# A state-space block and two experts on one core: z blocks between the first tiles, softplus one slot earlier, exponents moved out of the slots of the silu activations

## The chip, the cores and the metric

The kernel runs on one core of a Trainium2 chip. Its time is the device time in microseconds (us) of one launch. The kernel before takes 1415.49 us, the median of three runs (1415.41 to 1416.42).

## The reference

The input is 16 sequences of 256 tokens with 256 channels, in float32. The reference is a state-space (Mamba-2) block with a residual, then a block of two experts with a residual; cut to what matters:

```python
x = u
proj = einsum('bld,ed->ble', layernorm(x), W_in)         # 4352 conv rows, 256 z, 32 decay rates
xBC, z, A_log = split(proj); z = z + z_bias
A = -softplus(A_log)                                     # one rate per token and head
xBC = silu(conv_b + causal depthwise conv of xBC, 4 taps)
X, B, C = split(xBC)                                     # 32 heads of 8 channels, 64 states
# per head, in chunks of 128 tokens, cs = cumsum(A):
Y = (C @ B.T * exp(cs_l - cs_s) [s <= l]) @ X            # within a chunk
Y += exp(cs) * C @ state_of_the_chunk_before + D * X
y = rmsnorm(Y * silu(z)) * rms_w
x = x + layernorm(y @ W_out.T)
h = layernorm(x)
x = x + layernorm(expert_0(h) if its gate is larger else expert_1(h))
```

## The kernel before

Eight passes of 512 tokens (two sequences) run through the state-space block, one after the other; a second block of code then runs the experts. Within a pass the work is cut into 34 tiles of 128 projected channels: 2 tiles of x and 32 tiles of B and C. A pass has 32 slots. Slots 0 and 1 each take one x tile and one tile of B or C, every other slot one tile of B or C. TensorE (PE) makes a tile as six matmuls of 512 columns (`project`, L491), into one of two PSUM banks by turns. ScalarE (ACT) writes the newest convolution tap (`newest_tap`, L789), VectorE (DVE) adds the three older ones (`taps`, L1189). A tile can be started only when the last tap of the tile two before is done, since both use one bank.

The attention-like part runs over heads, one per slot, 11 slots behind the tiles; so the slots 0 to 10 of a pass finish the heads of the pass before. Each head needs a decay matrix: PE makes its exponents (`decay_exponents`, L581) in the one bank `p_d`, ACT takes the exponential (`decays`, L827), GpSimd (POOL) masks it (L957), and DVE multiplies it with the scores (`mix`, L1195), which PE makes for two heads at a time (`scores`, L595). Every fourth slot PE sums four heads (`mix_quad`, L611). The table LEAD says how many slots ahead of its mix a head's exponent stands: one exponent in most slots, two in slots 7, 15, 23 and 31, none in slots 1, 9, 17 and 25. An exponent that is not the last of its slot is "early" (`early_heads`), the last is "late" (`late_heads`); ACT takes a slot's late exponential at the start of its next slot (`last_heads`).

Eight slots are an octet of tiles. When an octet's tiles are complete, ACT applies silu to them in the next two slots whose number modulo 8 is 1 and 2 (`silu_pairs`, L798). Silu, exponential and logarithm stand in different activation tables here, so that the program has ACT_TABLE_LOADs between them. PE then makes transposes of B (L632), chunk states (L648), their transposes and the products with C (L669), through two shared PSUM banks `p_t` that jobs take by turns in a list fixed in advance (`slot_jobs`).

The z projection and the decay rates are four more jobs, ZA0 to ZA3, one for each 128 tokens (`project_za`, L491 with p_t); DVE copies them out (`take_za`). From the rates come softplus (`abs_a` on DVE, two activations in `softplus` on ACT, `softplus_sum` on DVE), the cumulative sums on PE (`cumsums`, L532, at the end of slot 4), their split into three parts on DVE (L1161 to L1169), and a round trip through DRAM by SyncE (SP) that spreads them over the rows that the exponents of the next 32 heads read (L425 to L455). At the end of slot 31 the normalised input of the next pass is transposed by PE (`norm_transposes`, L503) and split into two parts by DVE (`take_norm`, L1119 and L1121); all projections of the next pass read those.

Every engine runs its instructions in the order in which the code below issues them. Nothing is reordered by a scheduler; each engine has its own `one_pass`, and the order of lines in these functions is the order of the program.

Of the kernel before, what the change touches and what calls it, by code (L numbers as in the profile page):

```python
# [41 lines left out]
def za_blocks(n):  # L42

    return {0: (0,), 1: (1, 2), 2: (3,)}.get(n, ())
# [7 lines left out]
def slot_jobs(n, first):  # L52
    jobs = ["XH0+", "XH1+"] if n == SLOTS - 1 else []
    jobs += [f"ZA{c}" for c in za_blocks(n)]
# [46 lines left out]
LEAD = [3, 2, 2, 2, 2, 2, 2, 3]  # L101
# [65 lines left out]
def mamba_block(nc, w_hi, w_lo, u_in, xh_hi, xh_lo, w_up, w_down, u, w_tiles, w_za, z_bias, conv_w, conv_b, d_skip, rms_w, w_out, mats, pick, marks, cs_dram, x1_dram):  # L167


    with ExitStack() as ctx:  # L170
# [316 lines left out]
        def _(pe):  # L487
# [206 lines left out]
            def heads_and_octets(n, i):  # L694

                for head in early_heads(n, i):
                    decay_exponents(*head)
# [5 lines left out]
                if i < PAIRS:  # L703
                    for c in za_blocks(n):
                        project_za(i, c)
# [14 lines left out]
            def one_pass(i):  # L720
                first = i == 0
                for n in range(SLOTS):
                    quad = quad_at(n, i)
                    if quad:
                        mix_quad(*quad)
                    if n == SLOTS - 1:
                        norm_transposes(i + 1, i)
                    if n < XT:
                        project(i, 2 * n)
                    project(i, seq(n))  # L730
# [19 lines left out]
            for n in range(LAG + 2):  # L750
                quad = quad_at(n, PAIRS)
                if quad:
                    mix_quad(*quad)
                heads_and_octets(n, PAIRS)
# [13 lines left out]
        def _(act):  # L768
# [113 lines left out]
            def one_pass(i):  # L882
                first = i == 0
                for n in range(SLOTS):
                    for head in last_heads(n, i):
                        decays(*head)
                    take_octet(n, i)
# [11 lines left out]
                    for head in early_heads(n, i):  # L899
                        decays(*head)  # L900
# [8 lines left out]
                    if n == 3:  # L909
                        softplus(i)  # L910
# [145 lines left out]
        def _(dve):  # L1056
# [200 lines left out]
            def takes(n, i):  # L1257
                for c in za_blocks(n - 1):
                    take_za(i, c)
                take_octet(n, i)  # L1260
# [13 lines left out]
            def one_pass(i):  # L1274
                first = i == 0
                for n in range(SLOTS):
                    now = heads_at(n, i)
                    if n == 0 and now:
                        mix(*now)
                    takes(n, i)  # L1280
                    m = seq(n)
                    if n < XT:
                        if m > 1:
                            taps(i, m - 2, 0)
                        elif not first:
                            taps(i - 1, TILES - 1, 0)
                        taps(i, m - 1, 2)
                        taps(i, m - 1, 1)
                    taps(i, m - 1, 0)
                    if n == SLOTS - 1:  # L1290
                        mix(*now)
                        take_norm(i)
                    taps(i, m, 2)
                    if 0 < n < SLOTS - 1 and now:
                        mix(*now)
                    taps(i, m, 1)
                    if n == 3:
                        abs_a(i)
                    if n == 4:
# [503 lines left out]
```

## Time and profile before

| | |
|---|---|
| Median of three runs | 1415.49 us |
| The profiled execution | 1416.54 us |
| Its span, from the first to the last instruction | 1414.8 us |
| Mean granted clock of PE | 0.940 of full |
| PE busy | 1186.7 us, 84% of the span |
| DVE busy | 1039.0 us, 73% |
| ACT busy | 779.3 us, 55% |
| POOL busy | 483.1 us, 34% |

The profile counts an engine as busy while an instruction of its own runs. In a timeline each row gives the start in us from the start of the span, the time it took, engine, line, operation, what is written and read, and in brackets how long the engine had stood idle before it and which instruction ended the wait. Rows of equal instructions that follow each other are merged into one (x4 is four of them). PEclk is the clock that PE was granted: 1.00 is 2.4 GHz, 0.50 is 1.2 GHz. A line number is that of the kernel before.

### The profile page before, as it was taken

How to read it: one execution, taken by the hardware profiler on the slowest of the kernel's cores; microseconds unless marked ns; L12 is line 12 of the kernel's file. 1: busy time of each engine (PE TensorE's matmuls, PEld its weight loads, DVE VectorE, ACT ScalarE, POOL GpSimd, SP SyncE). 2: the span in 40 equal slices, each digit the busy share in tenths (PEclk: the TensorE clock that was granted, in tenths of full speed). 3: DMA queues.
4: the chain of work that ended last, by engine and by line, in shares of the span. 5: the costliest groups of instructions: out<-in, count | busy, mean ns of one | idle time of the engine just before them, and what ended most of it. 6: DMA issues, size and time to landing. Idle time of an engine off the chain costs nothing. (4 is left out here: it accounts for less than half of the span.)

```text
span 1414.8 us, 26508 instructions
## 1 busy us (share of the span) xinstructions
PE 1186.7 (84%) x10328; PEld 912.0 (64%) x10328; DVE 1039.0 (73%) x1927; ACT 779.3 (55%) x1158; POOL 483.1 (34%) x553
## 2 busy tenths in 40 slices
PE   2789879978987898799879987998799865999995
PEld 2566656656665666567656665676567544999995
DVE  6778868867886788678867887788778853657754
ACT  3475466655665565556556655665566642445452
POOL 2033113512251225122512151316031612675775
PEclk8899999998999899999999998999899976999998
DMA  7000000100010001000100010001000021121211
GB/s 213 8 2 3 16 8 17 32 1 8 17 32 1 9 17 32 1 8 17 32 1 8 17 32 1 8 17 32 1 8 16 17 90 55 41 65 45 81 40 45
DMA packets 33707, 38.65 MB, mean 27 GB/s; under 512 B 2708, under 2 KB 32180, under 8 KB 33072
## 3 DMA queue, kind: packets, MB, share of 16 engines
q1 hardware_dynamic: 33152, 35.92, 8.3%
q0 software_dynamic: 432, 1.05, 0.4%
q8 instruction: 82, 1.34, 0.4%
q14 instruction: 41, 0.34, 0.1%
HBM read 28.83 MB, written 9.18 MB: 27 GB/s over the span
## 5 line engine op out<-in xcount | busy, mean ns | idle before, releaser
L1189 DVE SCALAR_TENSOR_TENSOR bc<-p_proj,cw,bc 128x510 f32<-128x510 f32 (+2 forms) x768 | 561.4, 739 | 194.6 <-ACT bc L789 189.0
L957 POOL TENSOR_SCALAR_AFFINE_SELECT decay<-decay 128x512 f32<-128x512 f32 x256 | 163.0, 637 | 804.5 <-ACT decay L827 804.3
L789 ACT ACTIVATE bc<-p_proj,cb,cw 128x512 f32<-128x512 f32 x256 | 199.0, 777 | 361.1 <-PE p_proj L491 360.5
L491 PE MATMUL p_proj<-xh_hi,w_hi 128*128 128x512 f32 x544 | 248.7, 457 | 55.7 <-DVE bc L1189 34.2
L491 PE MATMUL p_proj<-xh_hi,w_lo 128*128 128x512 f32 x544 | 221.1, 406 | 0.0
L491 PE MATMUL p_proj<-xh_lo,w_hi 128*128 128x512 f32 x544 | 220.9, 406 | 0.0
L1195 DVE TENSOR_TENSOR decay<-p_g,decay 128x512 f32<-128x512 f32 x256 | 174.1, 681 | 34.2 <-PE p_g L595 33.8
L491 PEld LDWEIGHTS p_proj<-xh_hi,w_hi 128*128 128x128 f32 x544 | 106.9, 197 | 112.1 <-DVE bc L1189 49.1
L827 ACT ACTIVATE decay<-p_d 128x512 f32<-128x512 f32 x256 | 152.1, 594 | 37.6 <-PE p_d L581 37.2
L595 PE MATMUL p_g<-bc 64*128 64x128 f32 x2048 | 155.8, 290 | 16.9 <-DVE decay L1195 16.6
L595 PEld LDWEIGHTS p_g<-bc 64*128 64x128 f32 x2048 | 132.0, 194 | 54.3 <-issue 48.4
L581 PE MATMUL p_d<-d_mov,d_stat 46*128 46x128 bf16 x1024 | 102.3, 221 | 61.7 <-ACT decay L827 61.6
L581 PEld LDWEIGHTS p_d<-d_mov,d_stat 46*128 46x128 bf16 x1024 | 60.8, 95 | 130.9 <-ACT decay L827 77.0
L798 ACT ACTIVATE bc<-bc 128x1024 f32<-128x1024 f32 x128 | 128.0, 1049 | 2.2 <-DVE bc L1189 1.9
L491 PEld LDWEIGHTS p_proj<-xh_hi,w_lo 128*128 128x128 f32 x544 | 106.6, 196 | 25.6
L491 PEld LDWEIGHTS p_proj<-xh_lo,w_hi 128*128 128x128 f32 x544 | 108.4, 199 | 12.9
L611 PE MATMUL p_y<-decay,x_pad 128*32 128x128 f32 x2048 | 75.1, 291 | 2.7 <-DVE decay L1195 2.7
L1684 DVE TENSOR_TENSOR h_lo<-hid,h_hi 128x512 fp32r<-128x512 f32 x64 | 48.7, 761 | 37.9 <-ACT h_hi L1576 37.8
L1485 PE MATMUL p_dn<-w_hi,h_hi 128*128 128x256 f32 x256 | 73.2, 286 | 0.0
L1485 PE MATMUL p_dn<-w_hi,h_lo 128*128 128x256 f32 x256 | 72.6, 284 | 0.0
L1485 PE MATMUL p_dn<-w_lo,h_hi 128*128 128x256 f32 x256 | 72.4, 283 | 0.0
L1485 PE MATMUL p_up<-xh_hi,w_hi 128*128 128x512 f32 x128 | 54.0, 422 | 13.7 <-DVEq L1739 13.7
(160 smaller groups left out, 2004.4 us busy)
## 6 DMA issues: line engine op xcount, KB each, us to landing
x_in<-u SPq DMA_DIRECT2D x9, 512.0 KB, 3.9
bc<-w_tiles SPq DMA_DIRECT2D x4, 1088.0 KB, 11.5
z_raw<-u SPq DMA_DIRECT2D x8, 512.0 KB, 4.1
x_dram<-u_norm SPq DMA_DIRECT2D x8, 512.0 KB, 3.0
x_in<-x_dram SPq DMA_DIRECT2D x8, 512.0 KB, 3.9
x_res<-x_dram SPq DMA_DIRECT2D x8, 512.0 KB, 4.7
out<-y SPq DMA_DIRECT2D x8, 512.0 KB, 3.0
d_mov<-cs_dram SPq DMA_DIRECT2D x64, 12.0 KB
```

What stands on the lines that cost most here:

```text
L491: r = nc.tensor.matmul(out, x, y, start=(k == 0 and m == 0), stop=(last and m == 2))
L581: r = nc.tensor.matmul(p_d[:, c * P:(c + 1) * P], d_stat[rows, q, c * P:(c + 1) * P], d_mov[rows, q % 2, k // 2, c * P:(c + 1) * P], start ...
L595: r = nc.tensor.matmul(p_g[e][:, c * P:(c + 1) * P], bc[rows, tb, c * P:(c + 1) * P], bc[rows, tb + 1, c * P:(c + 1) * P], start=True, sto ...
L611: r = nc.tensor.matmul(p_y[32 * k:32 * (k + 1), c * P:(c + 1) * P], x_pad[:, at:at + 32], decay[:, (QUAD * t + k) % NL, c * P:(c + 1) * P] ...
L789: nc.scalar.activation(dst, p_proj[m % 2][:], ACT.Identity, bias=cb[:, m:m + 1], scale=cw[:, m, TAPS - 1:TAPS]).then_inc(s_tap3, 1)
L798: nc.scalar.activation(v, v, ACT.Silu).then_inc(s_silu, 1)
L827: nc.scalar.activation(decay[:, g % NL], p_d[:], ACT.Exp).then_inc(s_exp, 1)
L957: pool.affine_select(out=v, in_=v, compare_op=ALU.is_ge, fill=0.0, base=0, pattern=[[0, NBC], [1, P]], channel_multiplier=-1).then_inc(s_m ...
L1189: nc.vector.scalar_tensor_tensor(out=d3[:, :, shift:], in0=src[:, :, :SEQ - shift], scalar=cw[:, m, w:w + 1], in1=d3[:, :, shift:], op0=AL ...
L1195: nc.vector.tensor_tensor(decay[:, g % NL], p_g[g % 2][:], decay[:, g % NL], ALU.mult).then_inc(s_m, 1)
L1485: r = nc.tensor.matmul(out_, x, y, start=(first and m == 0), stop=(last and m == 2))
L1684: nc.vector.tensor_tensor(h_lo[:, m], hid[:, m % 2], h_hi[:, m].bitcast(F32), ALU.subtract).then_inc(f_hlo, 1)
```

## The change

Six things move, and no computation is added or taken out. The four z jobs stand in slots 0 and 1, one behind each of the four tiles; before, they stood in slots 0, 1, 1 and 2. Softplus moves from the end of ACT's slot 3 to its start, its first step on DVE to the start of slot 2, and its sum from the end of DVE's slot 4 to the end of slot 3. LEAD is 4 and 3 in its first two places, so that two exponents stand in slots 7, 0 (and 15, 16, and so on) and none in slots 1 and 2. In slots 0, 8, 16 and 24 the early exponent stands ahead of the tile, behind the sum of four heads. In slot 31 the transposes stand behind the tile, and on DVE the split of the transposed input stands ahead of the mix. In slot 0 DVE finishes the tile of slot 31 ahead of its mix.

```diff
 def za_blocks(n):
-    return {0: (0,), 1: (1, 2), 2: (3,)}.get(n, ())
+    return {0: (0, 1), 1: (2, 3)}.get(n, ())
...
-LEAD = [3, 2, 2, 2, 2, 2, 2, 3]
+LEAD = [4, 3, 2, 2, 2, 2, 2, 3]
...
             def heads_and_octets(n, i):
-                for head in early_heads(n, i):
-                    decay_exponents(*head)
+                if n % QH:
+                    for head in early_heads(n, i):
+                        decay_exponents(*head)
...
                 if i < PAIRS:
-                    for c in za_blocks(n):
+                    for c in za_blocks(n)[1:]:
                         project_za(i, c)
...
                     if quad:
                         mix_quad(*quad)
+                    if n % QH == 0:
+                        for head in early_heads(n, i):
+                            decay_exponents(*head)
+                    if n < XT:
+                        project(i, 2 * n)
+                        project_za(i, 2 * n)
+                    project(i, seq(n))
                     if n == SLOTS - 1:
                         norm_transposes(i + 1, i)
-                    if n < XT:
-                        project(i, 2 * n)
-                    project(i, seq(n))
                     heads_and_octets(n, i)
...
             # ScalarE
-                    for head in last_heads(n, i):
+                    for head in last_heads(n, i) + (early_heads(n, i) if n % QH == 0 else []):
                         decays(*head)
+                    if n == 3:
+                        softplus(i)
                     take_octet(n, i)
...
-                    for head in early_heads(n, i):
+                    for head in early_heads(n, i) if n % QH else []:
                         decays(*head)
...
-                    if n == 3:
-                        softplus(i)
...
             # VectorE
             def takes(n, i):
                 for c in za_blocks(n - 1):
                     take_za(i, c)
+                if n == 2:
+                    abs_a(i)
...
+                    if n == 0 and not first:
+                        taps(i - 1, TILES - 1, 0)
                     if n == 0 and now:
                         mix(*now)
...
                     if n == SLOTS - 1:
-                        mix(*now)
                         take_norm(i)
                     taps(i, m, 2)
-                    if 0 < n < SLOTS - 1 and now:
+                    if n and now:
                         mix(*now)
                     taps(i, m, 1)
                     if n == 3:
-                        abs_a(i)
-                    if n == 4:
                         softplus_sum(i)
```

The first place is ACT in slots 2 to 4 of a pass: the second silu pair, softplus (a_abs) and the newest taps (bc from p_proj). Before:

```order
L798 ACTIVATE bc<-bc 128x1024 x2
L827 ACT_TABLE_LOAD
L827 ACTIVATE decay<-p_d 128x512
L830 ACTIVATE b_tok<-p_t1 128x512
L789 ACTIVATE bc<-p_proj1,cb,cw 128x512
L817 ACTIVATE a_abs<-a_abs 128x128
L820 ACT_TABLE_LOAD
L820 ACTIVATE a_abs<-a_abs 128x128
L827 ACT_TABLE_LOAD
L827 ACTIVATE decay<-p_d 128x512
L830 ACTIVATE b_tok<-p_t0 128x512
L789 ACTIVATE bc<-p_proj0,cb,cw 128x512
```

The same place now:

```order
L805 ACTIVATE bc<-bc 128x1024 x2
L824 ACT_TABLE_LOAD
L824 ACTIVATE a_abs<-a_abs 128x128
L827 ACT_TABLE_LOAD
L827 ACTIVATE a_abs<-a_abs 128x128
L837 ACTIVATE b_tok<-p_t1 128x512
L796 ACTIVATE bc<-p_proj1,cb,cw 128x512
L834 ACT_TABLE_LOAD
L834 ACTIVATE decay<-p_d 128x512
L837 ACTIVATE b_tok<-p_t0 128x512
L796 ACTIVATE bc<-p_proj0,cb,cw 128x512
```

Softplus now stands ahead of the newest tap of slot 3 instead of ahead of that of slot 4; one exponential is gone from here, and the number of table loads is three in both.

The second place is ACT in slots 18 to 20, behind the second silu pair of an octet (z_silu is the silu of z). Before:

```order
L798 ACTIVATE bc<-bc 128x1024 x2
L811 ACTIVATE z_silu<-z_raw 128x1024
L827 ACT_TABLE_LOAD
L827 ACTIVATE decay<-p_d 128x512
L830 ACTIVATE b_tok<-p_t0 128x512
L789 ACTIVATE bc<-p_proj1,cb,cw 128x512
L827 ACTIVATE decay<-p_d 128x512
L830 ACTIVATE b_tok<-p_t1 128x512
L789 ACTIVATE bc<-p_proj0,cb,cw 128x512
```

The same place now:

```order
L805 ACTIVATE bc<-bc 128x1024 x2
L818 ACTIVATE z_silu<-z_raw 128x1024
L837 ACTIVATE b_tok<-p_t0 128x512
L796 ACTIVATE bc<-p_proj1,cb,cw 128x512
L834 ACT_TABLE_LOAD
L834 ACTIVATE decay<-p_d 128x512
L837 ACTIVATE b_tok<-p_t1 128x512
L796 ACTIVATE bc<-p_proj0,cb,cw 128x512
```

The table load and its exponential now stand behind the copy and the newest tap of slot 19, and one exponential has left the place.

The third place is DVE at the end of a pass, in slots 31 and 0: the taps (bc, xT), the mix (decay) and the split of the next pass's input (xh_hi, xh_lo). Before:

```order
L1206 TENSOR_TENSOR y_off<-p_t1,e_off 128x256
L1189 SCALAR_TENSOR_TENSOR bc<-p_proj0,cw,bc 128x2x253
L1195 TENSOR_TENSOR decay<-p_g0,decay 128x512
L1119 CAST xh_hi<-p_t0 128x512
L1121 TENSOR_TENSOR xh_lo<-p_t0,xh_hi 128x512
L1119 CAST xh_hi<-p_t1 128x512
L1121 TENSOR_TENSOR xh_lo<-p_t1,xh_hi 128x512
L1189 SCALAR_TENSOR_TENSOR bc<-p_proj1,cw,bc 128x2x255
L1189 SCALAR_TENSOR_TENSOR bc<-p_proj1,cw,bc 128x2x254
L1195 TENSOR_TENSOR decay<-p_g1,decay 128x512
L1189 SCALAR_TENSOR_TENSOR bc<-p_proj1,cw,bc 128x2x253
L1189 SCALAR_TENSOR_TENSOR xT<-p_proj0,cw,xT 128x2x255
```

The same place now:

```order
L1213 TENSOR_TENSOR y_off<-p_t0,e_off 128x256
L1196 SCALAR_TENSOR_TENSOR bc<-p_proj0,cw,bc 128x2x253
L1126 CAST xh_hi<-p_t1 128x512
L1128 TENSOR_TENSOR xh_lo<-p_t1,xh_hi 128x512
L1126 CAST xh_hi<-p_t0 128x512
L1128 TENSOR_TENSOR xh_lo<-p_t0,xh_hi 128x512
L1196 SCALAR_TENSOR_TENSOR bc<-p_proj1,cw,bc 128x2x255
L1202 TENSOR_TENSOR decay<-p_g0,decay 128x512
L1196 SCALAR_TENSOR_TENSOR bc<-p_proj1,cw,bc 128x2x254
L1196 SCALAR_TENSOR_TENSOR bc<-p_proj1,cw,bc 128x2x253
L1202 TENSOR_TENSOR decay<-p_g1,decay 128x512
L1196 SCALAR_TENSOR_TENSOR xT<-p_proj0,cw,xT 128x2x255
```

The split no longer stands behind the mix of slot 31, and the last tap of slot 31 (128x2x253) no longer behind the mix of slot 0.

## Rows read from the trace of the kernel before

**Rows 1.** Busy time by engine in one pass; columns: window, length, engines, PEclk, DMA.

```profile
480.00:620.00 140.00, 120.35 (x1116) 88.50 (x1116) 109.36 (x194) 82.42 (x123) 41.63 (x53) 0.95 0.05 15
```

**Rows 2.** PE's timeline from slot 31 of one pass to slot 8 of the next.

```profile
564.83 0.65 PE L503 MATMUL p_t<-mats_sb,u_norm 128*128 128x128 f32 x4 [1.21 <-DVE y_off L1206]
...
574.32 0.50 PE L491 MATMUL p_proj<-xh_hi,w_hi 128*128 128x512 f32 x1 [1.72 <-DVE bc L1189]
...
575.90 0.39 PE L581 MATMUL p_d<-d_mov,d_stat 46*128 46x128 bf16 x4
576.23 0.40 PE L491 MATMUL p_t<-za_hi,xh_hi 128*128 128x288 f32 x1
...
577.12 0.40 PE L491 MATMUL p_proj<-xh_hi,w_hi 128*128 128x512 f32 x1
...
581.14 1.16 PE L595 MATMUL p_g<-bc 64*128 64x128 f32 x16
...
597.48 0.60 PE L581 MATMUL p_d<-d_mov,d_stat 46*128 46x128 bf16 x4 [3.68 <-ACT decay L827]
...
600.96 1.89 PE L532 MATMUL p_t<-mats_sb,sp 128*32 128x128 f32 x8 [1.82 <-DVE sp L1152]
602.78 0.80 PE L491 MATMUL p_proj<-xh_hi,w_hi 128*128 128x512 f32 x1
...
605.64 1.74 PE L595 MATMUL p_g<-bc 64*128 64x128 f32 x16
...
614.91 1.08 PE L611 MATMUL p_y<-decay,x_pad 128*32 128x128 f32 x32
```

**Rows 3.** ACT's timeline around softplus in the same pass.

```profile
593.59 0.31 ACT L817 ACTIVATE a_abs<-a_abs 128x128 f32<-128x128 f32 x1 [2.27 <-DVE a_abs L1144]
593.91 1.28 ACT L820 ACT_TABLE_LOAD   x1
...
597.80 0.78 ACT L789 ACTIVATE bc<-p_proj,cb,cw 128x512 f32<-128x512 f32 x1
```

**Rows 4.** DVE's timeline in the same stretch.

```profile
568.25 0.69 DVE L1195 TENSOR_TENSOR decay<-p_g,decay 128x512 f32<-128x512 f32 x1 [2.82 <-PE p_g L595]
...
593.27 0.28 DVE L1144 SCALAR_TENSOR_TENSOR a_abs<-a_log 128x128 f32<-128x128 f32 x1
...
600.53 0.28 DVE L1152 SCALAR_TENSOR_TENSOR sp<-a_log,a_abs 128x128 f32<-128x128 f32 x1
602.88 0.68 DVE L1161 CAST cs_parts<-p_t 32x512 bf16<-32x512 f32 x1 [2.07 <-PE p_t L532]
```

**Rows 5.** The costliest groups: operation, count, busy us, mean ns of one, idle before.

```profile
L1189 DVE SCALAR_TENSOR_TENSOR bc<-p_proj,cw,bc 128x510 f32<-128x510 f32 (+2 forms) x768 | 561.4, 739 | 194.6 <-ACT bc L789 189.0
...
L827 ACT ACTIVATE decay<-p_d 128x512 f32<-128x512 f32 x256 | 152.1, 594 | 37.6 <-PE p_d L581 37.2
L798 ACT ACTIVATE bc<-bc 128x1024 f32<-128x1024 f32 x128 | 128.0, 1049 | 2.2 <-DVE bc L1189 1.9
```

**Rows 6.** Busy time in five us of slots 4 and 5, as in rows 1.

```profile
600.00:605.00 5.00, 4.04 (x13) 3.07 (x14) 2.83 (x6) 0.00 (x0) 0.00 (x0) 0.50 0.01 3
```

**Rows 7.** PE's timeline in slots 11, 19 to 20 and 27 of one pass.

```profile
489.21 0.39 PE L581 MATMUL p_d<-d_mov,d_stat 46*128 46x128 bf16 x4 [1.17 <-ACT decay L827]
...
520.28 0.39 PE L581 MATMUL p_d<-d_mov,d_stat 46*128 46x128 bf16 x4 [1.77 <-ACT decay L827]
...
521.35 1.81 PE L611 MATMUL p_y<-decay,x_pad 128*32 128x128 f32 x32
...
525.53 0.39 PE L581 MATMUL p_d<-d_mov,d_stat 46*128 46x128 bf16 x4
...
551.14 0.39 PE L581 MATMUL p_d<-d_mov,d_stat 46*128 46x128 bf16 x4 [0.44 <-ACT decay L827]
```

**Rows 8.** PE's timeline in slot 4 of the first pass.

```profile
51.42 1.89 PE L532 MATMUL p_t<-mats_sb,sp 128*32 128x128 f32 x8 [4.69 <-DVE sp L1152]
```

**Rows 9.** SP's timeline: the last loads for the exponents of slot 8.

```profile
609.51 0.60 SPq L455 DMA_DIRECT2D d_mov<-cs_dram  x2
```

More of the change, by code:

```diff
@@ L52, in slot_jobs @@
 def slot_jobs(n, first):
-    jobs = ["XH0+", "XH1+"] if n == SLOTS - 1 else []
-    jobs += [f"ZA{c}" for c in za_blocks(n)]
+    jobs = ["XH0+", "XH1+"] if n == SLOTS - 1 else [f"ZA{c}" for c in za_blocks(n)]
     q, v, tag = octet_of(n)
@@ L753, in _ @@
                     mix_quad(*quad)
+                if n % QH == 0:
+                    for head in early_heads(n, PAIRS):
+                        decay_exponents(*head)
                 heads_and_octets(n, PAIRS)
@@ L1282, in one_pass @@
                     if n < XT:
-                        if m > 1:
+                        if n:
                             taps(i, m - 2, 0)
-                        elif not first:
-                            taps(i - 1, TILES - 1, 0)
                         taps(i, m - 1, 2)
```

## The prediction

> **What bounds the kernel now.** I read the busy shares first, then who waits for whom, then the timelines of the three engines through one pass, then the same stretches by clock. No engine is full: in a window as long as a pass PE is busy for 120.35 of 140 us and DVE for 109.36 [rows 1]. The loss is in PE's waits, since PE's queue holds the next tiles behind whatever waits. They sit in few places. Where one pass goes over into the next PE waits 1.21 us for a bank and 1.72 us for the last tap of slot 31 [rows 2], while DVE stands 2.82 us on a mix, with the split of the next input queued behind it [rows 4]. Around softplus PE waits 3.68 us for one exponential and 1.82 us for the softplus sum [rows 2]. After that its clock is at 0.50, the lower of its two levels, 1.2 GHz [rows 6]: the tile of slot 5 takes 2.86 us (602.78 to 605.64) where a tile takes 1.58 (574.32 to 575.90) [rows 2]. In the slots behind each silu pair it waits 1.17, 1.77 and 0.44 us for an exponential that ACT can take only after silu and a table load [rows 7]. The second of these waits too is followed by a slow stretch: 4.18 us (521.35 to 525.53) for a quad of mixes and a tile [rows 7] that take 1.08 and 1.58 elsewhere [rows 2].
>
> **The change, first part: from slot 31 to slot 8.** I replay the stretch of rows 2, with the durations of this trace: tile 1.58, exponent 0.33 (575.90 to 576.23), z block 0.89 (576.23 to 577.12), scores 1.1, quad 1.0 [rows 2]; tap 0.74, exponential 0.59, a silu 1.05 [rows 5]; table load 1.28 [rows 3].
>
> The tile of slot 31 no longer stands behind the transposes and can begin at 562.97 (564.83 less the wait of 1.21 and the 0.65 of the first transposes). The transposes follow, and DVE's split, which no longer waits for the mix, runs beside PE's scores and exponents and is done at about 568.1. PE reaches the tile of slot 0 that needs it at 568.4, then a z block. The last tap of slot 31, now ahead of the mix of slot 0, ends at 570.7. So PE's second tile of slot 0 begins near 570.95, where it began at 574.32 [rows 2]: 3.4 us are won, with one z block and one exponent already done. The z blocks then fill PE between the tiles while ACT and DVE work on the taps; DVE has two to copy at a time and holds the tile of slot 1 until 576.6. ACT comes to silu at 579, ends the second pair at 585.1, and goes into softplus: load, exponential, load, logarithm, 3.2 us, to 588.25. DVE's first step of softplus is long done by then (582.1, before 593.27 [rows 4]). Then follow a copy, the tap of slot 3 (to 589.5), a third load and the exponential of slot 3, to 591.35.
>
> This is where a stall stays. PE has done its slot 4 tile at 588.8 and waits with the next exponent until 591.4: 2.6 us in place of 3.68. What goes is the second wait: the sum is formed at 591.7 at the end of DVE's slot 3, so the cumulative sums run at once behind the chunk states, and the tile of slot 5 starts at 593.4 instead of 602.78: 9.4 us. In slot 6 PE waits 0.65 us for a tap that DVE makes behind the split of the sums, and 0.4 for a copy. The quad of slot 8 begins at 605.0, where it stood at 614.91 [rows 2]: 9.9 us.
>
> From this I take 2 us for the clock. A wait of 1.77 us was followed by the lower level [rows 7], so 2.6 us will be too. The price lies between 1.6 us (4.18 less 1.08 and 1.58 [rows 2, 7]) and 2.2 us (1.28 on a tile, and half of the 1.82 us that the cumulative sums took from 600.96 to 602.78 [rows 2]). That leaves 7.9 us for each of seven passes, 55 us. The Trainium skill speaks against the change at this place: "TensorE: Matmul & The Clock Gate", section "HAM oscillation", tells of a kernel whose one wait per round of its loop put the clock down in every round. By that rule the 2 us are paid in each of the seven passes; without it they are not, and the time is that of the first rival. The trace's slow stretches, of which rows 6 and 7 show two, fit it.
>
> In the first pass there are no earlier heads and the wait for the softplus sum is 4.69 us [rows 8]. Some of it goes, since ACT has no silu before softplus there. Its bounds are 0 and those 4.69; I take 4, near the upper one, because the sum is due a slot earlier and nothing is queued ahead of it.
>
> **Second part: the octets.** Each pass has three more silu pairs. With no exponent in their two slots, PE's next one has no earlier exponential to wait for, so 1.17, 1.77 and 0.44 us go [rows 7], and with the second the slow stretch (1.6 us as above): 5.0 us in a pass. The exponent that left stands at the head of slots 8, 16 and 24 now, 0.33 us of PE there instead of here, so it costs nothing in sum. On ACT the copy and the tap come ahead of the table load, so the tap of slots 11, 19 and 27 is earlier by about 1.9 us (1.28 and 0.59), and DVE, which waited for it, follows. Eight passes: 40 us.
>
> **Costed at nothing.** The exponent at the head of a slot waits for the exponential before it (0.59), which ACT takes while PE sums four heads (1.08); if that cover were gone it would cost up to 0.6 us each time. In slot 8 it also needs the loads from DRAM, a tile earlier than before. SP issued the last of them, by 610.11, 7.2 us after DVE began the split at 602.88 [rows 4, 9]. In the replay the split begins at 594.45, so they are issued by 601.7, and needed at 606.0. No row shows their landing; before, they were used without a wait at about 617.5 (the quad at 614.91, 1.0, and a tile [rows 2]), 7.4 us after issue, so the wait now lies between 0 and 3.1 us; I take 0. ACT's table loads stay three around softplus. The load of the logarithm's table starts 0.01 us after the exponential of 0.31 us that began at 593.59 [rows 3]. The Trainium skill, "ScalarE: Activation LUTs", section "What ACT_TABLE_LOAD costs", counts a drain of about 1.38 us to each load on top of 1.28. By that, three loads would put the end of the exponential of slot 3 4.1 us later and bring the first part down to some 4 us. The trace disagrees: the load starts at once, and I give no chance to it.
>
> **Sum.** 55 + 4 + 40 = 99 us. The profiled execution took 1416.54 us (span 1414.8 and 1.74 around it), 1.05 above the median of the runs. 1416.5 less 99 is 1317.5, less 1.05 is 1316.
>
> **Rivals.**
> - *The clock stays up* in slots 4 to 6. The other waits of this part (1.21, 1.72) were not followed by a slow stretch. Then the first part gives 9.9 a pass: 69 + 4 + 40 = 113, or 1302 us.
> - *Softplus only moves.* ACT has silu, three table loads and two copies in a row, and if the tap of slot 3 is late enough to stop PE as before, with both waits, only the 3.4 us of slots 31 and 0 are won: 24 + 4 + 40 = 68, or 1347 us. For it speaks that ACT has no gap there; against it, that sum and cumulative sums come a slot sooner.
> - *DVE takes the octets' gain.* It is busy for 109 of 140 us [rows 1], and where PE comes earlier it may meet taps that are not done. If the three octet terms shrink to 1 us a pass, 55 + 4 + 8 = 67: 1348 us. Against it speaks that DVE itself waits for ACT's taps, 189.0 us in all [rows 5].
> - *The exponent at the head of the slot stops PE* (slower). Four exponents follow each other through the one bank in slots 7 and 0 of each octet, and PE has the tile queued behind the third. If each of the 32 heads of a slot waited as long as the longest exponent in these rows, 3.68 us [rows 2], that is 118 us: 1434 us. It decides from 3.1 us each (99 by 32). Against it stands the quad's 1.0 us of cover.
>
> **How the numbers follow.** Forecast 0.50, the clock stays up 0.18, softplus moves 0.16, DVE takes the octets 0.12, the head of the slot 0.04. A range from 1298 to 1356 us holds the first four with some us of play (the DRAM loads could add up to 22); what is left out is about 0.12. A measurement of this kernel tells a change from none at about 0.2%, or 2.8 us. Faster 0.95, the same 0.01, slower 0.04.
>
> **What would show it.** In the profile after: PE's tile of slot 0 directly behind a z block with no wait of over 0.5 us; the wait for the softplus sum gone from the list of waits; one wait of 2 to 3 us for an exponential in slot 4 of each pass, with a stretch at 0.5 behind it (none: the first rival); the waits of slots 11, 19 and 27 gone, with the clock at 1.00 in slots 20 and 21. A pass shorter by 8 us or less would prove me wrong, and so would a new wait of over 1 us at the head of slots 8, 16 or 24.

## The result, and the profile after

The changed kernel takes 1307.34 us (median of four runs, 1306.51 to 1308.12) against 1415.94 for the kernel before (median of four, 1415.41 to 1416.42): a ratio of 0.9233 with a 95% interval of 0.9217 to 0.9249, so 7.7% faster. The forecast was 1316 us, in a range of 1298 to 1356. The profiled execution took 1308.07 us (span 1306.3), 108.5 less than that of before, at a mean granted clock of 0.968 (before 0.940).

The page of the changed kernel, busy us and share of the span by engine:

```profile
PE 1148.9 (88%) x10328; PEld 894.4 (68%) x10328; DVE 1036.1 (79%) x1927; ACT 781.5 (60%) x1158; POOL 482.6 (37%) x553
```

The instructions are as many as before; what went is waiting. A pass now takes 125.65 us (139.96 before). In a window of the same 140 us as in [rows 1] PE is now busy for 129.72 us instead of 120.35 and DVE for 121.20 instead of 109.36 (columns as there):

```profile
480.00:620.00 140.00, 129.72 (x1251) 96.39 (x1249) 121.20 (x220) 89.53 (x134) 48.66 (x62) 0.99 0.05 15
```

A good ruler through the passes is the quad of mixes (the sum of four heads), since one stands at the head of every fourth slot. The table gives the time from one quad's start to the next, in us, in a pass from the middle, and the sum of the differences over the whole execution (eight passes; the stretches from slot 28 to slot 8 seven times).

| slots | before | after | difference | over the execution | forecast |
|---|---|---|---|---|---|
| up to the first quad of slot 16 | 89.87 | 85.97 | 3.90 | 3.9 | 4 |
| 28 to 0 | 16.57 | 14.80 | 1.77 | 12.4 | |
| 0 to 4 | 22.50 | 19.67 | 2.83 | 19.9 | |
| 4 to 8 | 23.77 | 18.38 or 18.70 | 5.39 or 5.07 | 36.0 | 28 to 8 together: 55 |
| 8 to 12 | 15.35 | 14.14 | 1.21 | 8.5 | |
| 12 to 16 | 14.91 | 14.92 | 0 | 0 | |
| 16 to 20 | 16.15 | 14.56 | 1.59 | 13.1 | |
| 20 to 24 | 16.46 (14.89 once, 15.23 in the first pass) | 14.89 (13.77 in the first) | 1.57 | 10.9 | |
| 24 to 28 | 14.25 | 13.96 | 0.29 | 2.3 | 8 to 28 together: 40 |
| all else | | | | 1.5 | 0 |
| sum | | | | 108.5 | 99 |

From slot 31 to slot 8 PE's timeline now reads as follows (start, duration, instruction, in brackets the idle time before it and what ended it), against [rows 2]:

```profile
513.01 1.09 PE L668 MATMUL p_t<-bc,states 128*64 128x128 f32 x16
...
515.53 1.03 PE L502 MATMUL p_t<-mats_sb,u_norm 128*128 128x128 f32 x8
...
517.94 1.08 PE L610 MATMUL p_y<-decay,x_pad 128*32 128x128 f32 x32
...
521.89 0.50 PE L490 MATMUL p_proj<-xh_hi,w_hi 128*128 128x512 f32 x1 [0.16 <-DVE bc L1196]
...
526.57 0.40 PE L490 MATMUL p_t<-za_hi,xh_hi 128*128 128x288 f32 x1 [0.21 <-DVE a_log L1147]
...
533.67 0.63 PE L631 MATMUL p_t<-mats_sb,bc 128*128 128x128 f32 x4 [0.88 <-ACT bc L805]
...
537.63 1.08 PE L610 MATMUL p_y<-decay,x_pad 128*32 128x128 f32 x32
...
542.45 0.39 PE L580 MATMUL p_d<-d_mov,d_stat 46*128 46x128 bf16 x4 [2.15 <-ACT decay L834]
...
543.85 1.91 PE L531 MATMUL p_t<-mats_sb,sp 128*32 128x128 f32 x8
...
547.61 1.16 PE L594 MATMUL p_g<-bc 64*128 64x128 f32 x16
...
556.33 1.08 PE L610 MATMUL p_y<-decay,x_pad 128*32 128x128 f32 x32
```

The waits of 1.21 and 1.72 us are gone: the transposes (L502) come without one, and the second tile of slot 0 waits 0.16 us. The exponent of slot 4 waits 2.15 us in place of 3.68. The cumulative sums (L531) follow with no wait where there were 1.82 us. A wait that the stretch did not show before stands at L631, 0.88 us for a silu.

ACT around softplus, against [rows 3], shows the three table loads of the replay, with the copy and the newest tap of slot 3 ahead of the third:

```profile
536.11 1.28 ACT L824 ACT_TABLE_LOAD   x1
537.40 0.31 ACT L824 ACTIVATE a_abs<-a_abs 128x128 f32<-128x128 f32 x1
537.73 1.28 ACT L827 ACT_TABLE_LOAD   x1
539.02 0.31 ACT L827 ACTIVATE a_abs<-a_abs 128x128 f32<-128x128 f32 x1
...
539.72 0.77 ACT L796 ACTIVATE bc<-p_proj,cb,cw 128x512 f32<-128x512 f32 x1
540.51 1.28 ACT L834 ACT_TABLE_LOAD   x1
541.80 0.60 ACT L834 ACTIVATE decay<-p_d 128x512 f32<-128x512 f32 x1
```

DVE, against [rows 4], splits the next input behind a tap, with no wait; it forms the sum (L1159) between two taps of slot 3, and waits only for the newest tap that ACT makes behind softplus:

```profile
515.77 0.73 DVE L1196 SCALAR_TENSOR_TENSOR bc<-p_proj,cw,bc 128x506 f32<-128x506 f32 x1
516.42 0.68 DVE L1126 CAST xh_hi<-p_t 128x512 fp32r<-128x512 f32 x1
...
540.52 0.75 DVE L1196 SCALAR_TENSOR_TENSOR bc<-p_proj,cw,bc 128x510 f32<-128x510 f32 x1 [3.51 <-ACT bc L796]
...
542.44 0.28 DVE L1159 SCALAR_TENSOR_TENSOR sp<-a_log,a_abs 128x128 f32<-128x128 f32 x1
...
545.81 0.68 DVE L1168 CAST cs_parts<-p_t 32x512 bf16<-32x512 f32 x1 [0.22 <-PE p_t L531]
```

In slots 16 to 20, against the middle of [rows 7], the exponent at 473.17 waits for nothing; small waits for a mix and for a silu are left:

```profile
459.71 1.08 PE L610 MATMUL p_y<-decay,x_pad 128*32 128x128 f32 x32
...
465.11 1.16 PE L594 MATMUL p_g<-bc 64*128 64x128 f32 x16 [0.48 <-DVE decay L1202]
...
469.79 0.63 PE L631 MATMUL p_t<-mats_sb,bc 128*128 128x128 f32 x4 [0.50 <-ACT bc L805]
...
473.17 0.39 PE L580 MATMUL p_d<-d_mov,d_stat 46*128 46x128 bf16 x4
...
474.28 1.08 PE L610 MATMUL p_y<-decay,x_pad 128*32 128x128 f32 x32
```

### The profile page after: what moved, and what is told of

It reads as the page before. It is cut to its first block and busy times, and to the rows that moved or that the text cites. A ratio compares the mean times of both kernels' runs of the same rounds, so it can differ in the third digit from the quotient of the medians.

```text
span 1306.3 us, 26508 instructions
## 1 busy us (share of the span) xinstructions
PE 1148.9 (88%) x10328; PEld 894.4 (68%) x10328; DVE 1036.1 (79%) x1927; ACT 781.5 (60%) x1158; POOL 482.6 (37%) x553
## 5 line engine op out<-in xcount | busy, mean ns | idle before, releaser
L490 PE MATMUL p_proj<-xh_hi,w_hi 128*128 128x512 f32 x544 | 243.3, 447 | 32.0 <-DVE bc L1196 21.1
L490 PE MATMUL p_proj<-xh_hi,w_lo 128*128 128x512 f32 x544 | 217.4, 400 | 0.0
L490 PE MATMUL p_proj<-xh_lo,w_hi 128*128 128x512 f32 x544 | 216.9, 399 | 0.0
L594 PE MATMUL p_g<-bc 64*128 64x128 f32 x2048 | 152.2, 286 | 16.8 <-DVE decay L1202 16.5
L594 PEld LDWEIGHTS p_g<-bc 64*128 64x128 f32 x2048 | 128.5, 189 | 52.3 <-issue 48.6
L490 PEld LDWEIGHTS p_proj<-xh_hi,w_hi 128*128 128x128 f32 x544 | 103.9, 191 | 79.6 <-DVE bc L1196 32.7
L580 PE MATMUL p_d<-d_mov,d_stat 46*128 46x128 bf16 x1024 | 100.2, 218 | 21.6 <-ACT decay L834 21.3
L490 PEld LDWEIGHTS p_proj<-xh_lo,w_hi 128*128 128x128 f32 x544 | 105.0, 193 | 12.6
L610 PE MATMUL p_y<-decay,x_pad 128*32 128x128 f32 x2048 | 70.0, 278 | 2.7 <-DVE decay L1202 2.7
```

Source lines behind the costliest of these rows:

```text
L490: r = nc.tensor.matmul(out, x, y, start=(k == 0 and m == 0), stop=(last and m == 2))
L580: r = nc.tensor.matmul(p_d[:, c * P:(c + 1) * P], d_stat[rows, q, c * P:(c + 1) * P], d_mov[rows, q % 2, k // 2, c * P:(c + 1) * P], start ...
L594: r = nc.tensor.matmul(p_g[e][:, c * P:(c + 1) * P], bc[rows, tb, c * P:(c + 1) * P], bc[rows, tb + 1, c * P:(c + 1) * P], start=True, sto ...
L610: r = nc.tensor.matmul(p_y[32 * k:32 * (k + 1), c * P:(c + 1) * P], x_pad[:, at:at + 32], decay[:, (QUAD * t + k) % NL, c * P:(c + 1) * P] ...
```

## The experiments

Three questions were open. Is each part worth what its own waits were, or does one part carry the rest? Did the z blocks bring anything? And why did the fall of the clock, charged with 14 us, cost next to nothing? In each experiment the theory is that a part is worth the waits that it takes out; the rival is that another engine, or another part, would have given that time anyway. Diffs are against the changed kernel unless they say otherwise; ratios are to the kernel before.

**The exponents put back (e_lead_back).** The order of the exponents is that of before; z blocks, softplus and the end of a pass stay as changed.

```diff
-LEAD = [4, 3, 2, 2, 2, 2, 2, 3]
+LEAD = [3, 2, 2, 2, 2, 2, 2, 3]
...
-                if n % QH:
-                    for head in early_heads(n, i):
-                        decay_exponents(*head)
+                for head in early_heads(n, i):
+                    decay_exponents(*head)
...
-                    if n % QH == 0:
-                        for head in early_heads(n, i):
-                            decay_exponents(*head)
```

> The changed kernel, with the exponents alone put back to their old slots and places (LEAD of before). Theory 1, that the waits behind silu come from the exponents in its slots: the stretches from slot 8 to slot 28 lose again what they gained, 1.2, 3.2 and 0.3 us a pass (clock at half in slot 20 included), in eight passes 37 us, and the exponent of slot 2 comes back behind the table load of softplus, some 0.6 us more in seven passes, 4 us: 1348 us, with PE waits of over 1 us for an exponential in slots 11 and 19. Theory 2, that the octets are faster because PE as a whole meets tiles earlier and not because of the exponents: under 1 us a pass is lost, 1307 to 1315 us.

Measured: 1341.55 us (1339.85 to 1344.04), ratio 0.9469 (0.9445 to 0.9493), 34.2 us above the changed kernel. The wait of the exponents is back in its sum, 50.1 us where the changed kernel has 21.3, and 8 to 12, 16 to 20 and 24 to 28 take 15.35, 16.15 and 14.25 us in most passes, as before. From 20 to 24 the kernel before was slow in seven of eight passes; here four are (16.44, 16.16 and 15.74 us, and the first pass with 14.99 at a clock of 0.90, where the changed kernel's takes 13.77 at 1.00). The other four take 14.88 or 14.89 us, though PE waits as long at the end of the stretch before as in [rows 7]:

```profile
493.24 0.40 PE L580 MATMUL p_d<-d_mov,d_stat 46*128 46x128 bf16 x4 [1.77 <-ACT decay L827]
```

In two passes the clock also fell in slots 12 to 16 (16.38 and 16.07 us instead of 14.9, at 0.90 and 0.92), behind the wait of 1.17 us in slot 11. In the kernel before the same wait was not followed by a slow stretch. The exponents are worth their waits, and the rival falls. The slots 4 to 8 are shorter here than in the changed kernel, 17.53 against 18.38 us, since PE's wait in slot 4 is 1.30 us and not 2.15. Slots 0 to 4 are longer, 21.02 against 19.67, with a wait of 1.17 us for an exponential there.

**Softplus put back (e_softplus_back).** All three steps stand where they stood; the z blocks stay.

```diff
# ScalarE, slot 3
-                    if n == 3:
-                        softplus(i)
                     take_octet(n, i)
...
                             silu_z(i)
+                    if n == 3:
+                        softplus(i)
...
# VectorE
-                if n == 2:
-                    abs_a(i)
...
                     if n == 3:
+                        abs_a(i)
+                    if n == 4:
                         softplus_sum(i)
```

> The changed kernel, with the three steps of softplus alone put back (first step at the end of DVE's slot 3, activations at the end of ACT's slot 3, sum at the end of DVE's slot 4); the z blocks stay in slots 0 and 1. Theory 1, that the place of softplus made the two waits around slot 4: the stretch from slot 4 to slot 8 goes from 18.4 back to about 23.8 us, 5.4 us in seven passes and 3 in the first: 1348 us, with a PE wait of 1 to 2 us for the sum and the clock at half behind it. Theory 2, that z blocks that are done a slot sooner are what shortens it, since softplus may start sooner: little is lost, 1307 to 1318 us.

Measured: 1339.37 us (1337.56 to 1340.43), ratio 0.9452 (0.9425 to 0.9479), 32.0 us above the changed kernel. The difference lies in the slots of softplus: 4 to 8 takes 22.3 to 22.8 us, 28.9 us more in seven passes, and the first quad of the first pass comes 3.7 us later. Both waits of [rows 2] in slots 4 and 5 are back, 5.40 us together where they were 5.50, on PE in that stretch:

```profile
553.20 1.08 PE L610 MATMUL p_y<-decay,x_pad 128*32 128x128 f32 x32
559.01 0.39 PE L580 MATMUL p_d<-d_mov,d_stat 46*128 46x128 bf16 x4 [3.14 <-ACT decay L834]
...
562.49 1.89 PE L531 MATMUL p_t<-mats_sb,sp 128*32 128x128 f32 x8 [2.26 <-DVE sp L1159]
```

Against the 2.15 us left in the changed kernel the waits are 3.25 us of some 4.1 in a pass. The clock of the stretch is 0.85 in all seven passes, where the changed kernel has 1.00 in four and 0.91 in three; I put the remaining 0.9 us to that. So the move of softplus is worth its two waits and some of the clock, and the rival "softplus only moves" is out.

**The end of a pass put back (e_edge_back).** On PE the transposes stand ahead of the tile of slot 31 again; on DVE the mix stands ahead of the split, and in slot 0 ahead of the last tap.

```diff
+                    if n == SLOTS - 1:
+                        norm_transposes(i + 1, i)
                     if n < XT:
                         project(i, 2 * n)
                         project_za(i, 2 * n)
                     project(i, seq(n))
-                    if n == SLOTS - 1:
-                        norm_transposes(i + 1, i)
...
# VectorE
-                    if n == 0 and not first:
-                        taps(i - 1, TILES - 1, 0)
                     if n == 0 and now:
                         mix(*now)
...
                     if n == SLOTS - 1:
+                        mix(*now)
                         take_norm(i)
...
```

> The changed kernel, with the order at the end of a pass alone put back: the transposes ahead of the tile of slot 31, the split behind the mix, the last tap of slot 31 behind the mix of slot 0. Theory 1, that this order makes the 1.77 us from slot 28 to slot 0 and most of the 2.8 us from slot 0 to slot 4: 3.4 us in seven passes, 1331 us. Theory 2, that only the wait for the bank (1.2 us) is worth something and the z block between the tiles of slot 0 hides the rest: 8 us, 1316 us.

Measured: 1333.31 us (1331.92 to 1335.46), ratio 0.9411 (0.9388 to 0.9433), 26.0 us above: 16.58 us from 28 to 0 and 21.30 from 0 to 4, 1.78 and 1.63 us more than in the changed kernel, in each of seven passes. DVE's wait for the mix is back (33.1 us in all, the longest 3.3; 8.5 in the changed kernel).

**The z blocks put back as well (e_z_softplus_back).** This kernel differs from e_softplus_back in the z blocks alone.

```diff
# against e_softplus_back
-    return {0: (0, 1), 1: (2, 3)}.get(n, ())
+    return {0: (0,), 1: (1, 2), 2: (3,)}.get(n, ())
...
-                    for c in za_blocks(n)[1:]:
+                    for c in za_blocks(n):
...
                         project(i, 2 * n)
-                        project_za(i, 2 * n)
```

> The changed kernel with softplus put back as in e_softplus_back (1339.4 us) and the z blocks as well, in slots 0, 1, 1 and 2. Theory 1, that the z blocks between the tiles only allow softplus to be earlier and are worth nothing by themselves: the stretch from slot 0 to slot 4 stays at 19.6 us, 1339 to 1341 us. Theory 2, that they fill PE while taps are made: one block of 0.9 us a pass comes back as a wait, and slot 2 or 3 is late by it, 6 us in seven passes, 1345 us.

Measured: 1339.79 us (1337.57 to 1347.73), ratio 0.9459 (0.9422 to 0.9497), where e_softplus_back has 0.9452. 0 to 4 takes 19.66 us in both. By themselves the z blocks bring nothing that can be measured. The traces show where their gain goes: PE's waits of 0.95 and 0.86 us for taps in slots 0 to 4 are down to 0.16 and one of 0.2, and a wait of 0.9 us for a silu stands in slot 2 in their place. The z blocks also bring the inputs of softplus a slot sooner. Its first step on DVE reads the last block, so by the order of the code they are a condition of its move; no run moves softplus without them.

**The exponents alone (e_lead_only).** Against the kernel before:

```diff
-LEAD = [3, 2, 2, 2, 2, 2, 2, 3]
+LEAD = [4, 3, 2, 2, 2, 2, 2, 3]
...
-                for head in early_heads(n, i):
-                    decay_exponents(*head)
+                if n % QH:
+                    for head in early_heads(n, i):
+                        decay_exponents(*head)
...
+                    if n % QH == 0:
+                        for head in early_heads(n, i):
+                            decay_exponents(*head)
...
# ScalarE
-                    for head in last_heads(n, i):
+                    for head in last_heads(n, i) + (early_heads(n, i) if n % QH == 0 else []):
...
```

> The kernel before with the change of the exponents alone (LEAD, and the early exponent at the head of slots 0, 8, 16 and 24). Theory 1, that the parts add: it gains what the changed kernel lost without it, 34 us, 1382 us, with the slots 16 to 20 and 8 to 12 at 14.6 and 14.1 us, and the wait of 3.7 us in slot 4 shorter or the same. Theory 2, that the gain of the octets is taken up where one pass goes over into the next when that is left as it was: over 1400 us.

Measured: 1366.03 us (1365.13 to 1368.53), ratio 0.9637 (0.9611 to 0.9664): 49.9 us from this part alone, more than the 34 to which I had it from its removal, so both expectations missed. Its rows in slots 4 and 5, PE:

```profile
574.34 0.39 PE L581 MATMUL p_d<-d_mov,d_stat 46*128 46x128 bf16 x4 [2.96 <-ACT decay L834]
577.82 1.89 PE L532 MATMUL p_t<-mats_sb,sp 128*32 128x128 f32 x8 [2.26 <-DVE sp L1159]
```

The excess over the octets lies in slots 0 to 8, where the replay had given this part nothing: 0 to 4 takes 21.31 us instead of 22.50 and 4 to 8 takes 22.78 instead of 23.77, together 2.2 us in a pass, 15 in seven. One exponential fewer stands on ACT among the silus of slots 1 and 2. The octets themselves fall to what the changed kernel has (14.56, 14.88, 13.96 and 14.14 us). With the kernels above this makes a ladder, in which every step is one part:

| added to the kernel before | us | step |
|---|---|---|
| nothing | 1415.9 | |
| exponents | 1366.0 | -49.9 |
| and the end of a pass | 1339.8 | -26.2 |
| and the z blocks | 1339.4 | -0.4 |
| and softplus (all of the change) | 1307.3 | -32.0 |

The first step is known to some 4 us only: the runs of the kernel before that were made beside e_lead_only have a median of 1419.6 us (1414.6 to 1421.3). Taken out of the whole, the exponents cost 34 us; put in first, they give 50. The rest is shared. With softplus ahead, the stretch from 0 to 8 has only 0.5 us left for them (21.02 and 17.53 in e_lead_back, 19.67 and 18.38 after), and 20 to 24 was slow in fewer passes of e_lead_back than of the kernel before.

**A longer wait (e_longer_wait).** Does a stall of PE in slot 4 lead to a lower clock, and what is that worth? Six copies of a_abs onto itself between the two activations of softplus make ACT 2.0 us later; no value changes.

```diff
-                act.wait_ge(s_sp1, i + 1)
+                for c in range(6):
+                    act.wait_ge(s_sp1, i * 7 + c + 1)
+                    nc.scalar.activation(a_abs[:].rearrange("p a b -> p (a b)"), a_abs[:].rearrange("p a b -> p (a b)"),
+                                         ACT.Copy).then_inc(s_sp1, 1)
+                act.wait_ge(s_sp1, i * 7 + 7)
```

> The changed kernel with softplus made longer on ACT by six in-place copies of 128 columns between its exponential and its logarithm, some 2 us, so that PE's wait in slot 4 is 4.1 us instead of 2.15; the result stays the same. Theory 1, that a wait there costs its length and the clock's fall 1.7 to 2 us more, as I charged: the clock falls in all passes, 3.7 to 4 us in seven passes, 1334 us. Theory 2, that the clock's fall is hidden there, since DVE's split of the sums, and not PE, sets the pace of slots 4 to 6: 2 us in seven passes, 1321 us, with the clock at half in slots 4 and 5 of every pass.

Measured: 1326.43 us (1324.51 to 1327.98), ratio 0.9351 (0.9321 to 0.9380), 19.1 us above the changed kernel, between the two expectations. The same stretch, slots 4 to 8, in three passes of it that follow each other (window, length, engines, PEclk, DMA):

```profile
420.58:442.06 21.48, 17.10 (x158) 12.64 (x157) 15.28 (x26) 13.06 (x25) 3.21 (x6) 0.84 0.04 10
548.98:569.74 20.76, 16.20 (x158) 11.98 (x157) 15.13 (x26) 13.06 (x25) 3.21 (x6) 0.92 0.04 10
676.68:698.12 21.44, 17.06 (x159) 12.64 (x158) 15.29 (x27) 13.06 (x25) 3.22 (x6) 0.84 0.04 10
```

And in three passes of the changed kernel:

```profile
412.28:430.66 18.38, 14.86 (x159) 11.02 (x158) 15.03 (x26) 11.08 (x19) 3.20 (x6) 1.00 0.05 12
537.63:556.33 18.70, 16.20 (x159) 12.02 (x158) 15.19 (x27) 11.19 (x19) 3.21 (x6) 0.91 0.05 11
663.22:681.92 18.70, 16.17 (x159) 11.94 (x158) 15.11 (x26) 11.10 (x19) 3.21 (x6) 0.91 0.05 12
```

With a wait of 2.15 us in each of its seven passes, the changed kernel's mean clock here is 1.00 in four and 0.91 in three. Where it fell, PE's own work took 1.3 us more (16.20 against 14.86) and the stretch only 0.3 us more (18.70 against 18.38). With 2 us more of waiting the clock is down in all seven passes, at 0.92 and 0.84 in turn. The first kind of pass takes 20.76: 2.06 above 18.70, at nearly the same clock, so the wait is paid in full. The second takes 0.7 more. The fall is worth 0.3 us here at one depth and about 1.0 at the next, not 1.6 to 2.2.

Where the rest of it goes, the changed kernel's trace shows. In the four passes at 1.00 PE has two more waits for DVE in this stretch, both in slot 6, for a tap and for a copy of the states:

```profile
423.41 0.50 PE L490 MATMUL p_proj<-xh_hi,w_hi 128*128 128x512 f32 x1 [0.63 <-DVE bc L1196]
...
425.79 1.09 PE L668 MATMUL p_t<-bc,states 128*64 128x128 f32 x16 [0.39 <-DVE states L1184]
```

In the three passes at 0.91 both are gone: PE comes later by its own slowness, and DVE's work (15.03 and 15.11 to 15.19 us) is done by then. So 1.0 of the 1.3 us was time in which PE would have waited anyway. e_edge_back shows the same two waits in the three of its passes at 1.00 and in none of the four at 0.91.

**Softplus split (v_split).** The way to a better version: the stall left in slot 4 comes from ACT taking softplus whole, ahead of the newest tap of slot 3 and the exponential on which PE waits. Here softplus stands behind that tap, the exponential stands between its two activations (one table serves both), and the sum moves back to DVE's slot 4, but behind one tap.

```diff
-                    for head in last_heads(n, i) + (early_heads(n, i) if n % QH == 0 else []):
+                    for head in (last_heads(n, i) if n != 4 else []) + (early_heads(n, i) if n % QH == 0 else []):
                         decays(*head)
-                    if n == 3:
-                        softplus(i)
...
+                    if n == 3:
+                        softplus_exp(i)
+                        for head in last_heads(n + 1, i):
+                            decays(*head)
+                        softplus_log(i)
...
# VectorE
+                    if n == 4:
+                        softplus_sum(i)
...
-                    if n == 3:
-                        softplus_sum(i)
```

> A version on the changed kernel: softplus stands behind the newest tap of slot 3 on ACT, in two steps, the exponential of slot 3 between them; its sum stands on DVE in slot 4 behind the last tap of slot 3. So ACT has its three table loads at the same places in number, but the tap of slot 3 is 3.1 us earlier and the exponential that PE waits for in slot 4 is 2.5 us earlier. Theory 1, that this wait of 2.15 us on PE and the 3.5 us on DVE before it are on the path: 2.2 us in seven passes, 1292 us, PE's wait in slot 4 under 0.5 us. Theory 2, that the sums' way through DVE (2.5 us of split ahead of a tap) sets the pace of slots 4 to 6: the wait goes to slot 6, under 0.5 us a pass, 1304 to 1307 us.

Measured: 1294.64 us (1292.80 to 1296.27), ratio 0.9136 (0.9114 to 0.9158), 12.7 us below the changed kernel and the fastest of all. ACT in slots 3 and 4 of it:

```profile
530.81 0.78 ACT L796 ACTIVATE bc<-p_proj,cb,cw 128x512 f32<-128x512 f32 x1
531.60 1.28 ACT L824 ACT_TABLE_LOAD   x1
532.90 0.31 ACT L824 ACTIVATE a_abs<-a_abs 128x128 f32<-128x128 f32 x1
533.11 0.58 ACT L836 ACTIVATE decay<-p_d 128x512 f32<-128x512 f32 x1
533.71 1.28 ACT L829 ACT_TABLE_LOAD   x1
```

PE there has no wait at the exponent, and 0.98 us at the chunk states:

```profile
531.97 1.08 PE L610 MATMUL p_y<-decay,x_pad 128*32 128x128 f32 x32
...
534.57 0.39 PE L580 MATMUL p_d<-d_mov,d_stat 46*128 46x128 bf16 x4
...
535.95 0.65 PE L647 MATMUL p_t<-b_tok,x_dec 128*32 128x128 f32 x16 [0.98 <-ACT b_tok L839]
536.38 1.04 PE L531 MATMUL p_t<-mats_sb,sp 128*32 128x128 f32 x8
```

4 to 8 takes 16.94 to 16.98 us in every pass, and the clock stays at 1.00 in the stretch of this pass:

```profile
531.97:548.92 16.95, 14.78 (x159) 11.02 (x158) 14.86 (x26) 11.06 (x18) 3.19 (x6) 1.00 0.05 13
```

Of the 15.3 us by which the profiled execution is shorter, this stretch gives 10.9 and the first pass 1.1; the rest lies almost wholly behind the last pass, and I have no part of the edit to put it to.

**Transposes deferred (v_defer).** On top of v_split, aimed at the new wait for silu: the first B transposes of each octet, and the jobs queued behind them, stand behind the next slot's tile on PE.

```diff
# against v_split
+                if i == PAIRS or n % QH != 2:
+                    octet_jobs(n, i)
...
+                    if n % QH == 3:
+                        octet_jobs(n - 1, i)
```

> v_split (1294.6 us) with the first transposes of B of each octet, and what follows them in the list of jobs of that slot, put behind the tile of the next slot on PE, so that PE makes a tile while ACT applies silu. Theory 1, that the waits of 0.35 to 0.9 us for silu in slots 2, 10, 18 and 26 are on the path: some 2.5 us in each pass, 20 us, 1275 us. Theory 2, that the tile ahead of them waits for taps, and that ACT then waits for the transposes behind its second silu: 0 to 8 us, 1287 to 1295 us.

Measured: 1301.20 us (1300.22 to 1302.54), ratio 0.9178 (0.9154 to 0.9202), 6.6 us above v_split: a miss. The wait for silu (22.0 us in v_split) is gone, but PE's tiles now wait for taps in its place, 52.4 us in all (21.9 in v_split). From its list of waits (engine, line, releaser: us, times, longest):

```profile
PE p_proj L490 <- DVE bc L1210: 52.4, 66, 2.1
```

0 to 4 takes 20.12 us (19.67 in v_split) and 24 to 28 14.40 (13.96). I read it so: the transposes filled the time that DVE needs for its taps, and the 0.9 us at L631 is slack that otherwise appears one tile later.

## Why the prediction was right, and where it was not

**The end of a pass: right.** The replay had 3.4 us a pass; the two stretches of e_edge_back show 3.4 (1.78 and 1.63), and its whole time 3.7 (26.0 by seven). The terms named for it (the tile ahead of the transposes, the split ahead of the mix) are what the rows show.

**Softplus: right in mechanism, nearly so in size.** The forecast was a wait of 2.6 us in slot 4 and none for the sum; measured are 2.15 us and none. From slot 28 to slot 8 the difference is 10.0 us in a pass where the clock stays and 9.7 where it falls; the replay had 9.9 before the clock. It put the quad of slot 8 at 605.0, 43.1 us behind this row of the kernel before:

```profile
561.94 1.09 PE L669 MATMUL p_t<-bc,states 128*64 128x128 f32 x16
```

In the changed kernel it stands 43.32 us behind the same products (513.01 to 556.33, shown above), in a pass in which the clock fell. That the replay lands so close is partly luck, since the exponents alone took 2.2 us out of these slots (e_lead_only), which I had not counted, and the z blocks made room for softplus and gave nothing else.

**The clock: the step that failed.** "From this I take 2 us for the clock", 14 us in all. That a wait of 2 us may be followed by the lower level held in three of seven passes. The price did not. I took it from stretches in which nearly nothing but PE's own work stood between two of its marks, and charged it in full on top of a replay that itself had PE wait 0.65 us for a tap and 0.4 us for a copy in slot 6. Those waits came as forecast, 0.63 and 0.39 us, where the clock stayed up, and where it fell they took up 1.0 of the 1.3 us that PE's work took longer. What was charged with 14 us cost about 1 (three times 0.3). The Trainium skill ("TensorE: Matmul & The Clock Gate", section "HAM oscillation") tells of a kernel where the wait of each round puts the clock down in each round. Here that held for the longer wait of e_longer_wait, seven of seven, and not for the 2.15 us of the changed kernel, three of seven, nor for the waits behind silu ahead of slot 20 (1.77 us, 2.12 in the first pass), four slow stretches in eight in e_lead_back and seven in eight in the kernel before. The first rival, the clock stays up, at 1302 us, had the price nearly right, and I gave it 0.18; the measured 1307.34 lies nearer to it than to the forecast.

**The octets: right, somewhat too large.** The forecast was 1.17, 1.77, 0.44 and 1.6 us, eight times; 1.21, 1.59, 0.29 and 1.57 came, 34.7 us in all instead of 40 (39.8 before rounding). (The 1.6 should have read 1.52, by the 4.18, 1.08 and 1.58 that it was taken from.) Of the 5.1 us that lack, 0.9 are that slots 8 to 12 hold this wait in seven passes only, 1.9 the slow stretch of 20 to 24, which was missing in one pass of the kernel before and shorter in the first, and 2.3 the second and third number. Those go with a longer wait in the same slots, that of the B transposes for silu, which the replay did not have. In sum it is 21.7 us where it was 7.2, and 15.0 in e_lead_only: 7.8 us come with the exponents alone. Another 6.3 stand in slot 2 and come with the z blocks (15.0 in e_z_softplus_back, 21.3 in e_softplus_back). From the list of waits of the changed kernel:

```profile
PE p_t L631 <- ACT bc L805: 21.7, 31, 1.7
```

v_defer shows that this move of the transposes does not win it back.

**First pass, loads, table loads: right.** 3.9 us of 4; the cumulative sums of slot 4 begin with no wait at 48.40 (4.69 before, [rows 8]). The loads from DRAM were costed at nothing with 0 to 3.1 us as bounds. The only wait for them is 0.18 us, in slot 8 of the first pass:

```profile
59.45 0.39 PE L580 MATMUL p_d<-d_mov,d_stat 46*128 46x128 bf16 x4 [0.18 <-DMA d_mov<-cs_dram]
```

The loads of tables stay three, and each next activation begins 1.29 us after the load does (536.11 to 537.40).

**The rivals.** "DVE takes the octets' gain" did not come: the octet terms stand at 4.7 us a pass. "The exponent at the head of the slot stops PE": there is no wait at the head of slots 8, 16 and 24 but that one of 0.18. "Softplus only moves" was tried by e_softplus_back and fell.

**The sum.** Forecast 55 + 4 + 40 = 99; measured 68.3 + 3.9 + 34.7, and 1.5 elsewhere, 108.5. Of the 9.5 us missed, 13.3 are the boundary, whose clock was charged with 14; the octets take back 5.3.

## What to carry to other kernels

Where an engine runs its queue in order, look for what stands between a table load and the instruction that another engine waits for; moving one exponential out of the two slots of each silu pair was worth 50 us of 1416 here, and setting softplus behind a tap, with another exponential between its two steps, 13 more. A lower clock is to be charged only with what the slowed engine adds beyond the waits that it has for other engines in the same stretch: list those waits at the full clock first, from the trace or from the replay. And the parts of such a change are not additive: try a part both alone and taken out of the whole, since here the same part was worth 50 us first and 34 last.

## What the runs showed of the hardware

The same wait in each pass of a loop was not followed by the same clock. In the changed kernel 2.15 us gave 1.00 in four passes and 0.91 in three; in e_edge_back, with the same order in slots 4 to 8, it was 1.00 in three and 0.91 in four. In e_longer_wait about 4.2 us gave 0.92 and 0.84 in strict turn over seven passes. A wait of 1.17 us in slot 11 was followed by the lower level in two of seven passes of e_lead_back, and in none of the kernel before. What sets the turn, I leave open: no run varied the position of the wait alone.
